# High and low halves of the values in one stationary tile for the value product of an attention kernel

**Profile.** How to read it: one execution, slowest core, us unless ns; L and a number is a source line. 1 busy time by engine, 2 the same in 40 slices (tenths; PEclk the granted TensorE clock), 3 DMA queues, 4 the chain that set the end, 5 groups by cost and what they waited for, 6 DMA issues and landing times. The chain is left out here.

```text
span 4446.3 us, 62969 instructions
## 1 busy us (share of the span) xinstructions
PE 3893.4 (88%) x21562; PEld 3456.9 (78%) x21562; DVE 2611.3 (59%) x4703; ACT 1835.4 (41%) x3256; POOL 419.1 (9%) x221
## 2 busy tenths in 40 slices
PE   5799999988999999583999999479999999997557
PEld 4799999977999999462778787469889888896345
DVE  4466666654565565346454555447777777775544
ACT  2355555544555555210323332135444544453122
POOL 0000000000000000020333342000000000000225
PEclk9899999988999999785999999689999999997768
DMA  3544443414433343322443342242222222220344
GB/s 111 196 132 157 145 131 127 146 45 146 130 103 104 101 122 85 78 77 72 133 128 117 115 124 85 69 163 64 89 69 85 90 63 90 62 64 16 107 140 119
DMA packets 273258, 467.09 MB, mean 105 GB/s; under 512 B 49156, under 2 KB 181380, under 8 KB 260812
## 3 DMA queue, kind: packets, MB, share of 16 engines
q1 hardware_dynamic: 260044, 445.05, 32.1%
q0 software_dynamic: 13056, 19.86, 2.5%
HBM read 291.97 MB, written 101.76 MB: 89 GB/s over the span
## 5 line engine op out<-in xcount | busy, mean ns | idle before, releaser
L723 ACT ACTIVATE a_pt<-a_tp 121x600 fp32r<-121x600 f32 x512 | 344.3, 672 | 748.3 <-PE a_tp L644 748.3
L68 PE MATMUL a_up<-a_wv_hi,a_c_lo 128*121 128x512 f32 x1152 | 475.5, 413 | 77.2 <-DVE a_wv_lo L754 77.2
L68 PE MATMUL a_up<-a_c_hi,a_wk_lo 128*128 128x362 f32 (+1 forms) x1536 | 525.9, 342 | 0.0
L68 PE MATMUL a_up<-a_c_lo,a_wk_hi 128*128 128x362 f32 (+1 forms) x1536 | 506.5, 330 | 0.0
L68 PE MATMUL a_up<-a_c_hi,a_wk_hi 128*128 128x362 f32 (+1 forms) x1536 | 506.1, 329 | 0.0
L717 ACT ACTIVATE a_work<-a_sc,a_neg_max 100x722 f32<-100x722 f32 x497 | 429.5, 864 | 88.9 <-DVE a_neg_max L796 86.7
L796 DVE TENSOR_REDUCE a_neg_max<-a_sc 100x1 f32<-100x722 f32 x497 | 449.3, 904 | 24.7 <-PE a_sc L636 19.1
L644 PE MATMUL a_tp<-ident,a_work 100*121 100x100 f32 x3072 | 418.0, 273 | 43.4 <-DVE a_work L786 33.6
L68 PE MATMUL a_up<-a_wv_lo,a_c_hi 128*121 128x512 f32 x1152 | 455.9, 396 | 0.0
L68 PE MATMUL a_up<-a_wv_hi,a_c_hi 128*121 128x512 f32 x1152 | 455.6, 395 | 0.0
L806 DVE TENSOR_TENSOR a_pt<-a_tp,a_pt 121x600 fp32r<-121x600 f32 x512 | 399.6, 780 | 90.6 <-ACT a_pt L723 75.2
(11 more groups left out here) (257 smaller groups left out, 7482.0 us busy)
## 6 DMA issues: line engine op xcount, KB each, us to landing
f_w_raw<-in_L_w SPq DMA_DIRECT2D x80, 1024.0 KB
a_c_hi<-ctx_parts SPq DMA_DIRECT2D x32, 1452.0 KB, 6.3
a_c_lo<-ctx_parts SPq DMA_DIRECT2D x32, 1452.0 KB, 10.5
a_q_in<-queries SPq DMA_DIRECT2D x512, 50.0 KB, 2.1
a_c_raw<-in_ctx_t SPq DMA_DIRECT2D x16, 1452.0 KB, 6.4
ctx_parts<-a_c_hi SPq DMA_DIRECT2D x16, 1452.0 KB, 4.9
ctx_parts<-a_c_lo SPq DMA_DIRECT2D x16, 1452.0 KB, 8.1
a_kx<-a_k_low SPq DMA_DIRECT2D x256, 90.5 KB, 2.1
```

Of the source, the lines that this page charges most:

```text
L68: last = nc.tensor.matmul(out, w, m, start=(first and n == 0), stop=(final and n == len(todo) - 1))
L723: nc.scalar.activation(pt_hi[:, :, s[2] % HP, :].rearrange("p (a j) q -> p a j q", a=2), tp[0:KR, :, 0:3 * NQ].rearrange("p a (j q) -> p a ...
```

**Starting point.**

- time, median of 3 runs: 4449.74 us (4439.83 to 4453.96)
- time of the profiled execution: 4448.47 us, span 4446.3 us
- busy share of the span: PE, DVE, ACT: 88%, 59%, 41%
- stretch 700 to 1800 us (layer 0 attention): PE, DVE, ACT busy, granted clock: 1061.81, 644.09, 565.64 us of 1100; 0.98
- stretch 3000 to 4100 us (layer 1 attention): PE, DVE, ACT busy, granted clock: 1054.26, 795.35, 536.33 us of 1100; 0.97
- eviction of the value product, layer 0: L738 ACT 128x200 x128, L830 DVE 64x100 x256: 428 and 260 ns each (medians)
- eviction of the value product, layer 1: L833 DVE 32x100 x256: 318 ns each (median)
- weight load of 128 columns of v_hi or v_lo (PEld): 187 to 196 ns each, beside the matmuls

**Reference program.**

```python
q = (queries @ Wq.T + bq).reshape(b, nq, H, D_K).transpose(0, 2, 1, 3)
k = (keys @ Wk.T + bk).reshape(b, nk, H, D_K).transpose(0, 2, 1, 3)
v = (values @ Wv.T + bv).reshape(b, nk, H, D_V).transpose(0, 2, 1, 3)
att = jnp.einsum('bhqd,bhkd->bhqk', q, k) * scale
att = jax.nn.softmax(att, axis=-1)
out = jnp.einsum('bhqk,bhkd->bhqd', att, v)
...
x = x + _L0_xattn_ref(_layernorm(x, axis=-1), ctx_1024, ctx_1024, ...)
x = x + _L0_ffn_ref(...)
x = x + _L1_xattn_ref(_layernorm(x, axis=-1), ctx_1024, ...)
x = x + _L1_ffn_ref(...)
```

**Patch.** The high and low parts of the values are kept in one tile `v`, in which a group of 64 channels has its 64 high columns and its 64 low columns side by side (high first for the first group of a tile, low first for the second). One matmul multiplies both at once, so that high and low results come out on different halves of the partitions, and the product of the two low parts is now among them. Layer 0 has one group per head: 6 matmuls of 200 columns (high and low probabilities of the head) for each of two heads, in place of 6 of 400 and 6 of 200. Layer 1 has two heads in a group: 12 matmuls of 200 columns for each of two groups, in place of 18 of 400. On eviction ScalarE copies the half with the low values to the other partitions, in two instructions; VectorE adds it to the other half, with the bias. In layer 0 VectorE has two more additions, since the two parts of the probabilities lie in different columns.

```diff
@@ -370,17 +370,16 @@
 
         kx = st.sb("kx", [P, 2 * TT, KPAD], F32R)
         k_low = st.sb("k_low", [P, 2, KA], F32R)
-        v_hi = st.sb("v_hi", [KR, 2, KT, TW], F32R)
-        v_lo = st.sb("v_lo", [KR, 2, KT, TW], F32R)
+        v = st.sb("v", [KR, 2, KT, TT, 4, TW // (2 * TT)], F32R)
+        HALF = P // 2
+        GH = HALF // HD
 
         q_in = st.sb("q_in", [P, NH, 2, NQ], F32R)
         work = st.sb("work", [P, 4 * TW], F32)
         w_raw = work[:, :].rearrange("p (c n) -> p c n", c=DC)
         probs = work[0:NQ, 0:2 * NKP].rearrange("p (a n) -> p a n", a=2)
-        pt = st.sb("pt", [KR, KT, 2, HP, NQ], F32R)
-        pt_hi, pt_lo = pt[:, :, 0], pt[:, :, 1]
-        BOTH = 2 * HP * NQ <= 512
-        pv_rest = st.sb("pv_rest", [P, HP * NQ], F32) if BOTH else None
+        pt = st.sb("pt", [KR, KT, 2, 2, GH, NQ], F32R)
+        pv_rest = st.sb("pv_rest", [P, GH * NQ], F32)
         o_t = st.sb("o_t", [P, 2, TT, NQ], F32)
         bk = st.sb("bk", [P, TT], F32)
         bv = st.sb("bv", [P, TT], F32)
@@ -405,6 +404,7 @@
         s_done, max_done, exp_done, inv_done, p_done = (st.sem(n) for n in ("s_done", "max_done", "exp_done", "inv_done", "p_done"))
         t_done, t_hi, t_lo = st.sem("t_done"), st.sem("t_hi"), st.sem("t_lo")
         pv_done, rest_done, o_done = st.sem("pv_done"), st.sem("rest_done"), st.sem("o_done")
+        lo_added = st.sem("lo_added")
         o_stored = [st.sem(f"o_stored{i}") for i in range(2)]
         passed = st.sem("passed")
 
@@ -453,6 +453,15 @@
 
 
         first_odd = next(k for k in range(1, NH, 2) if any(part[0] == K(3, 1, 0) for slot in plan[:k - DEFER] for part in slot))
+
+        def v_block(u):
+
+            return up[bank_of[u]][0:KR, :].rearrange("p (t g n) -> p t g n", t=TT, g=2)
+
+        def pt_part(k, part):
+
+            h = k % HP
+            return pt[:, :, h // GH, part, h % GH, :].rearrange("p (a j) q -> p a j q", a=2)
 
         def scores_at(k, last):
             return up_all[:, 0:2] if last and k % 2 and k >= first_odd else sc
@@ -660,19 +669,16 @@
                             if t == 0:
                                 pe.wait_ge(unit_lo, unit_count(vb, V(5)))
                             pe.wait_ge(o_done, group(vb, t))
-                            if BOTH:
-
-                                both, upper = pv[:, 0:2 * HP * NQ], pv[:, 0:HP * NQ]
+                            for g in range(2):
+                                out = pv[:, g * 2 * NQ:(g + 1) * 2 * NQ]
                                 for j in range(KT):
-                                    todo = [(both, v_hi, pt[:, j]), (upper, v_lo, pt_hi[:, j])]
-                                    for out, w, moving in reversed(todo) if j == KT - 1 else todo:
-                                        mm = nc.tensor.matmul(out, w[:, vp, j, cols], moving, start=(j == 0 and out is both),
-                                                              stop=(j == KT - 1 and out is both))
-                                mm.then_inc(pv_done, 1)
-                            else:
-                                product(nc, pv[:, 0:HP * NQ], [
-                                    ((v_hi[:, vp, j, cols], v_lo[:, vp, j, cols]), (pt_hi[:, j], pt_lo[:, j]))
-                                    for j in range(KT)]).then_inc(pv_done, 1)
+                                    w = v[:, vp, j, t, 2 * g:2 * g + 2]
+                                    if GH == 1:
+                                        mm = nc.tensor.matmul(out, w, pt[:, j, g], start=(j == 0), stop=(j == KT - 1))
+                                    else:
+                                        nc.tensor.matmul(out, w, pt[:, j, g, 1], start=(j == 0), stop=False)
+                                        mm = nc.tensor.matmul(out, w, pt[:, j, g, 0], start=False, stop=(j == KT - 1))
+                            mm.then_inc(pv_done, 1)
 
                 batches(pe, program)
 
@@ -699,7 +705,7 @@
                             ins = nc.scalar.activation(kx[:, 2 * t + odd, lo:lo + n], up[bank_of[u]][:, 0:n],
                                                        ACT.Identity, bias=bk[:, t:t + 1])
                     else:
-                        ins = nc.scalar.activation(v_hi[:, (par + rel) % 2, t], up[bank_of[u]][0:KR, :], ACT.Copy)
+                        ins = nc.scalar.activation(v[:, (par + rel) % 2, t, :, 0::3], v_block(u), ACT.Copy)
                     ins.then_inc(unit_hi, 1)
 
                 for u in order:
@@ -720,7 +726,7 @@
                         elif s[0] == "turn":
                             g = head(s[1], s[2])
                             act.wait_ge(t_done, g + 1)
-                            nc.scalar.activation(pt_hi[:, :, s[2] % HP, :].rearrange("p (a j) q -> p a j q", a=2),
+                            nc.scalar.activation(pt_part(s[2], 0),
                                                  tp[0:KR, :, 0:3 * NQ].rearrange("p a (j q) -> p a j q", j=3),
                                                  ACT.Copy).then_inc(t_hi, 1)
                         elif s[0] == "evacuate":
@@ -732,11 +738,14 @@
                                 act.wait_ge(unit_done, slot_count(b, K(3, 1, 0)))
                                 act.wait_ge(ctx_kept[cp], (half_b + 1) * 32)
                             nc.scalar.activation(c_hi[:, cp, c], c_raw[:, c], ACT.Copy).then_inc(ctx_hi_done, 1)
-                        elif s[0] == "values" and BOTH:
+                        elif s[0] == "values":
 
                             act.wait_ge(pv_done, group(s[1], s[2]) + 1)
-                            nc.scalar.activation(pv_rest[:], pv[:, HP * NQ:2 * HP * NQ], ACT.Identity,
-                                                 bias=bv[:, s[2]:s[2] + 1]).then_inc(rest_done, 1)
+                            act.wait_ge(o_done, group(s[1], s[2]))
+                            for g in range(2):
+                                to, of = slice(g * HALF, (g + 1) * HALF), slice((1 - g) * HALF, (2 - g) * HALF)
+                                nc.scalar.activation(pv_rest[to], pv[of, g * 2 * NQ:g * 2 * NQ + GH * NQ],
+                                                     ACT.Copy).then_inc(rest_done, 1)
 
                 batches(act, program, peeled=3)
 
@@ -770,7 +779,7 @@
                                                              op0=ALU.add, op1=ALU.subtract)
                     else:
                         vp = (par + rel) % 2
-                        ins = nc.vector.tensor_tensor(v_lo[:, vp, t], up[bank_of[u]][0:KR, :], f32(v_hi[:, vp, t]),
+                        ins = nc.vector.tensor_tensor(v[:, vp, t, :, 1:3], v_block(u), f32(v[:, vp, t, :, 0::3]),
                                                       ALU.subtract)
                     ins.then_inc(unit_lo, 1)
 
@@ -802,11 +811,9 @@
                         elif s[0] == "turn":
                             g = head(s[1], s[2])
                             dve.wait_ge(t_hi, g + 1)
-                            h = s[2] % HP
-                            nc.vector.tensor_tensor(pt_lo[:, :, h, :].rearrange("p (a j) q -> p a j q", a=2),
+                            nc.vector.tensor_tensor(pt_part(s[2], 1),
                                                     tp[0:KR, :, 0:3 * NQ].rearrange("p a (j q) -> p a j q", j=3),
-                                                    f32(pt_hi[:, :, h, :]).rearrange("p (a j) q -> p a j q", a=2),
-                                                    ALU.subtract).then_inc(t_lo, 1)
+                                                    f32(pt_part(s[2], 0)), ALU.subtract).then_inc(t_lo, 1)
                             if waiting is not None:
                                 normalise(b, waiting)
                                 waiting = None
@@ -819,19 +826,24 @@
                         elif s[0] == "values":
                             _, vb, t = s
                             op = par if vb is b else 1 - par
-                            dve.wait_ge(rest_done if BOTH else pv_done, group(vb, t) + 1)
+                            dve.wait_ge(rest_done, 2 * (group(vb, t) + 1))
                             if t == 0:
 
                                 dve.wait_ge(o_stored[op], half_b * 16)
+                            if GH == 1:
+                                for g in range(2):
+                                    rows = slice(g * HALF, (g + 1) * HALF)
+                                    lo = pv[rows, (2 * g + 1) * NQ:(2 * g + 2) * NQ]
+                                    nc.vector.tensor_tensor(pv_rest[rows], lo, pv_rest[rows], ALU.add).then_inc(lo_added, 1)
                             for j in range(HP):
                                 rows = slice(j * HD, (j + 1) * HD)
-                                here = slice(j * NQ, (j + 1) * NQ)
-                                if BOTH:
-                                    ins = nc.vector.tensor_tensor(o_t[rows, op, t, :], pv[rows, here], pv_rest[rows, here],
```

(11 more changed lines are left out.)

**Predicted.** TensorE was taken to bound both attention layers, but closely. Of 135 us saved, layer 0 would keep some 45 to 50 us and layer 1 about nothing: 4450 - 45 = 4405 us, range 4360 to 4438.

**Effect.** New time over old: 0.9913, so faster.

The changed kernel takes 4413.1 us (median of 4 executions, 4410.7 to 4416.4), against 4450.2 us for the kernel before: a ratio of 0.9913 with a 95% interval of 0.9897 to 0.993, or 37 us less. The profiled execution took 4413.8 us, with a span of 4412.1 us; its granted clock was 0.928 on average, against 0.93 before.

What follows compares the result with a forecast made beforehand.

Steps and rivals of the forecast that it cites:

- That TensorE saves time in both layers: Value products on TensorE: 77 us saved in layer 0 and about 60 us in layer 1, 135 us in the whole.
- That layer 0 gives part of it back in the slots that hold one value unit, 0.4 us in each: Layer 0's one-unit slots: longer eviction gives back 0.4 us each, two-unit slots nothing; layer 0 keeps 45 to 50 us.
- That layer 1 gains nothing, since the copies eat what the product saves: Layer 1: two ScalarE copies of 0.4 us before VectorE's eviction eat the 0.9 us saved; gain -10 to +20 us.
- That the longer eviction might delay the maximum by more than TensorE saves, in both layers: Both layers: eviction delays the maximum 0.2 us more than TensorE saves in each of 192 products, 4490 us; slower 0.07.

**Why the prediction was right, and where its terms were off.**

The change made the kernel 37 us (0.9%) faster, 4450.2 to 4413.1 us. The main cause: TensorE needs 0.44 us less for each of 128 value products of layer 0 and 0.59 us less for each of 64 in layer 1, 94 us together, and the longer eviction on ScalarE and VectorE gives some 60 us of them back, because VectorE's next maximum, and through it the exponential and the next scores, stand behind it. The new matmuls with the old eviction took 4357.3 us, the old matmuls with the new eviction 4519.2 us, both beside a kernel before at 4456.6: -99 and +63 us, which add up to the change. The forecast of 4405 us missed by only 8 us, and that is partly luck: it had 135 us of saving and 90 given back, and both were too large.

- *That TensorE saves time in both layers.* Right, but 94 us and not 135. This is the mis-sized term. The prediction took 0.10 us for a 200-column matmul with its weight load, from two such matmuls that stood between 400-column ones. Twelve in a row start 0.111 us apart, so that a layer 0 product fell to 1.33 us and not to 1.2, and a layer 1 product from 3.26 to 2.67 us and not from 3.4 to 2.4. With 100 columns in place of 200 the interval is still 0.11 us: at these sizes it is the matmul with its own weight load that costs, not the columns that it multiplies. By the Trainium skill, TensorE: Matmul & The Clock Gate, section "LDWEIGHTS (loading the stationary operand)", a load takes its columns divided by 1.2 in nanoseconds, an estimate of 107 ns for 128 columns. The 111 ns here agree with that to within 4 ns; no run varied the columns loaded.
- *That layer 0 gives part of it back in the slots that hold one value unit, 0.4 us in each.* Right about the slots and nearly about the sum, but not about the single slot. Layer 0 gave back 22 us of 56 (1582.7 us with the new matmuls and the old eviction, 1604.5 with the new one), 0.34 us for each of the 64 slots with one value unit; compared from one head's scores to the next, those with two units gave back nothing (6.87 to 6.88 us with either eviction). In the slot that the prediction read, of the second pass, the way from the end of the product to the maximum grew from 1.23 to 2.10 us, by 0.87 us against 0.85 forecast. There the scores came no later, and only the transposes behind them did, by 0.14 to 0.19 us in each. Nearly three quarters of what layer 0 gave back fell in its first pass, most of it at one place in each sequence, behind the third product: there the two engines split the context ahead of the eviction, the maximum came 1.16 us later, the slack was 0.64 us, and the scores came 0.57 us late. The net gain was 34 us and not 45 to 50, because of the interval above.
- *That layer 1 gains nothing, since the copies eat what the product saves.* Right by the mechanism named, with both terms too large: the product is 0.59 us shorter and not 0.9 to 1.0, and the two ScalarE copies of 0.33 us put 0.72 us more between product and eviction, not 0.9. So VectorE, which began 3.46 us after the product's start, begins 3.59 us after it; and four slots with one product among them take 17.32 us from scores to scores in place of 17.19 (medians inside a sequence). For 64 products that is a loss of 8 us. With the change in layer 1 alone the kernel had a ratio of 0.9991 (0.9982 to 1.0001).
- *That the longer eviction might delay the maximum by more than TensorE saves, in both layers.* Not so on the whole: in layer 1 the delay is 0.13 us above the saving in each product, where the prediction had set 0.2, and the borders of the sequences make up for it; in layer 0 TensorE saves more than twice of what is given back.

That layer 1's stretch from first to last product is 1124.2 us before and after, to the tenth, is chance: on balance, the 8 us lost inside the sequences came back at the borders of the sequences. At every second one TensorE's weight loads sit idle with no releaser in the profile. Before, they did so twice, 1.4 to 1.6 us ahead of the scores and 1.6 to 1.8 ahead of the transposes, and the granted clock of the slot behind was 0.69 to 0.83 at five of the six borders, so that part of it ran at 1.2 GHz. With the change they did so once, for 2.3 to 2.8 us, and the clock fell at two of the six (0.64 and 0.78). The six borders cost 28 us before and 18.5 after, beyond the usual time of the two slots.

With the scores ahead of the value product, layer 1 gained 47 us from the change, where TensorE's shorter products account for 38. The rest lies, on balance, at the same borders: with the old matmuls they cost 31 us, and the clock fell at all six (0.60 to 0.85); with the new ones they cost 16 us, and it fell at two (0.65 and 0.66); the last sequence takes some 4 us of that back. The old matmuls paid 16 us for the new eviction in layer 0 and the new ones 22; the difference is mainly at that one place of the first pass, where the scores came 0.12 us late with the old matmuls and 0.57 with the new.

What stays open: what TensorE's weight loads wait for at the borders of the sequences, and why the clock falls there less often with the new matmuls. No run took the borders by themselves.

**What to carry to other kernels.**

Before work is moved from TensorE to an eviction, see which instruction stands behind the eviction on its engine, and whether TensorE waits for that: a saving of 94 us became 37 because a maximum stood there. Read the slack in every kind of slot: one slot of layer 0 had 0.96 us, another 0.64, and most of the loss was in the other. The place of the eviction was worth more here than its length, and the right place differs by slot: in the changed kernel, moving VectorE's part behind the next normalisation gave layer 0 its whole gain and, in the kernel before, cost layer 1 some 41 us, while moving the product behind the next scores gave layer 1 81 us and cost layer 0 22; with each in its layer the kernel took 4315.7 us, 3.1% less than before. Price many short matmuls from a run of them, not from one between long ones.

**What the runs showed of the hardware.**

A 200-column matmul with a weight load of 128 columns cost 0.111 us in a run of twelve or twenty-four, and a 100-column one 0.106 to 0.11; between 400-column matmuls, two 200-column ones had shown 0.10 us each. ScalarE's copy of 64 partitions to the other 64 took 249 ns for 64x100 and 332 ns for 64x200, while the copy of 128x200 with a bias, which two of the first kind replace in layer 0, took 428 ns. No run copied 64 partitions to the same 64, so a price of the move itself is not shown.
